# Attention scores in fp32 with the 64 keys stationary, queries moving, turned back for the softmax

### What is the reference?

```python
q_nope = jnp.einsum('bshd,hdc->bshc', q_nope, wkv_b[:, :NOPE])        # 128 per head
kv = rmsnorm(kv, kv_norm_w)                                           # 128, shared by the heads
scores = (jnp.einsum('bshc,btc->bsht', q_nope, kv)
          + jnp.einsum('bshr,btr->bsht', q_pe, k_pe)) / math.sqrt(QKD)   # q_pe, k_pe: 64, rotated
scores = jax.nn.softmax(scores + mask, axis=-1)                       # causal, 64 x 64 per sequence and head
out = jnp.einsum('bsht,btc->bshc', scores, kv)
out = jnp.einsum('bshc,hdc->bshd', out, wkv_b[:, NOPE:])
return out.reshape(bs, seq_len, H * VD) @ wo_w.T + wo_b
```

### Which lines change?

The queries' nope part and the rotated rope part are no longer split: both stay fp32, as do the keys. In the scores a sequence's 64 keys are stationary and 128 query columns (two heads of 64 tokens) move; the result has keys on its partitions, 64 of either sequence. The rope part's four operands (two heads by two sequences) use 64 rows and 64 columns of the array each. VectorE adds the causal mask, now turned, while it copies the result to SBUF, and four transposes turn the scores back before the softmax. The rope part is turned in four transposes of 128 columns, where two heads share a transpose. The rope projection of the next unit is cut in two halves, with the transposes of the scores between them.

```diff
             def turn_rope(g, u):
-                pe.wait_ge(s["rot_lo"], u + 1)
-                pe.wait_ge(s["k_lo"], g + 1)
-                for j in range(T2):
-                    out = b_rope[j][:].rearrange("p (n b h q) -> p n b h q", n=HU // 2, b=2, h=2)
-                    for h in range(HU):
-                        last = t_.transpose(out[:, h // 2, :, h % 2], rot_parts[:, j, h].bitcast(F32).rearrange("p x r -> p (x r)"),
-                                            ident[:].rearrange("p (b q) -> p b q", b=2))
-                last.then_inc(s["rot_turned"], 1)
+                pe.wait_ge(s["rot_ready"], u + 1)
+                pe.wait_ge(s["k_done"], g + 1)
+                turn(b_rope, lambda k: rot[:, k // 2, P * (k % 2):P * (k % 2) + P], HB // 2).then_inc(s["rot_turned"], 1)
...
+            def turn_scores(u):
+
+                pe.wait_ge(s["masked"], 2 * (u + 1))
+                turn(b_sc, lambda k: scT[:, P * k:P * k + P], HB // 2).then_inc(s["s_turned"], 1)
...
             def scores(g, u):
-                pe.wait_ge(s["q_lo"], 4 * (u + 1))
-                pe.wait_ge(s["qpe_done"], 2 * (u + 1))
-                pe.wait_ge(s["k_lo"], g + 1)
+                pe.wait_ge(s["q_done"], 4 * (u + 1))
+                pe.wait_ge(s["qpe_done"], u + 1)
+                pe.wait_ge(s["k_done"], g + 1)
                 pe.wait_ge(s["pT_lo"], u)
+                out = [bank[:, 0:HB // 2 * SEQ].rearrange("p (j m q) -> p j m q", j=T2, m=HU // 2) for bank in b_sT]
                 for j in range(T2):
-                    parts = b_s[j][:].rearrange("p (n x k) -> p n x k", x=2, k=SEQ)
-                    for n in range(HU):
-                        m, b = n // 2, n % 2
-                        out = parts[:, n].rearrange("p x k -> p (x k)")
-                        nope = keys_all[:, 0, j, b].rearrange("p x k -> p (x k)")
-                        rope = keys_all[:, 1, j, b].rearrange("p x k -> p (x k)")
-                        t_.matmul(out, qT_hi[:, m, 2 * j + b].rearrange("p h q -> p (h q)"), nope, start=n == 0, stop=False)
-                        t_.matmul(out, qT_lo[:, m, 2 * j + b].rearrange("p h q -> p (h q)"), nope, start=False, stop=False)
-                        t_.matmul(out, qpe[:, j, m, b].rearrange("p h q -> p (h q)"), rope, start=False, stop=False)
-                    t_.matmul(parts[:, :, 0], ident_b[:], causal[:].unsqueeze(1).broadcast_to([P, HU, SEQ]), start=False,
-                              stop=True).then_inc(s["scored"], 1)
+                    for h in range(2):
+                        for b in range(2):
+                            rows, tok = slice(SEQ * b, SEQ * b + SEQ), slice(SEQ * (2 * j + b), SEQ * (2 * j + b) + SEQ)
+                            t_.matmul(out[h][rows, j], keys_all[:, 0, j, b], qT[:, h::2, tok], start=j == 0, stop=False)
+                for j in range(T2):
+                    for h in range(2):
+                        for b in range(2):
+                            rows, of = slice(SEQ * b, SEQ * b + SEQ), slice(SEQ * h, SEQ * h + SEQ)
+                            mm = t_.matmul(out[h][rows, j], keys_all[of, 1, j, b], qpe[of, j, :, b], start=False,
+                                            stop=j == T2 - 1)
+                mm.then_inc(s["scored"], 1)
...
                     scores(g, u)
                     if n == 3 and has_next(g):
                         turn_keys(g + 1)
-                    if n < 3:
-                        rope_unit(g, n + 1, u + 1)
-                    elif has_next(g):
-                        rope_unit(g + 1, 0, u + 1)
+                    ahead = (g, n + 1) if n < 3 else (g + 1, 0)
+                    rope_half(*ahead, u + 1, 0)
+                    turn_scores(u)
+                    rope_half(*ahead, u + 1, 1)
```

On VectorE:

```diff
-            def q_part(n, u):
-                for h in range(HU):
-                    dve.wait_ge(s["q_hi"], 4 * u + 2 * (h // 2 + 1))
-                    v.scalar_tensor_tensor(qT_lo[:, h // 2, :, h % 2],
...
+            def mask(u):
+
+                dve.wait_ge(s["scored"], u + 1)
+                dve.wait_ge(s["s_turned"], u)
+                for h in range(2):
+                    v.tensor_tensor(scT[:].rearrange("p (n h q) -> p n h q", h=2, q=SEQ)[:, :, h],
+                                    b_sT[h][:, 0:HB // 2 * SEQ].rearrange("p (n q) -> p n q", q=SEQ),
+                                    causal[:].unsqueeze(1).broadcast_to([P, HB // 2, SEQ]), ALU.add).then_inc(s["masked"], 1)
+
             def shift(u):
 
                 dve.wait_ge(s["exped"], u)
-                for j in range(T2):
-                    dve.wait_ge(s["scored"], 2 * u + (j + 1))
-                    parts = b_s[j][:].rearrange("p (n x k) -> p n x k", x=2, k=SEQ)
-                    v.tensor_copy(sc[:, HU * j:HU * j + HU], parts[:, :, 1]).then_inc(s["copied"], 1)
-                    dve.wait_ge(s["copied"], 2 * u + (j + 1))
-                    v.tensor_tensor(sc[:, HU * j:HU * j + HU], parts[:, :, 0], sc[:, HU * j:HU * j + HU], ALU.add).then_inc(s["summed"], 1)
-                dve.wait_ge(s["summed"], 2 * (u + 1))
-                v.tensor_reduce(mx[:], sc[:], AX_X, ALU.max).then_inc(s["maxed"], 1)
+                dve.wait_ge(s["s_turned"], u + 1)
+                rows = b_sc[:].rearrange("p (n k) -> p n k", k=SEQ)
+                v.tensor_reduce(mx[:], rows, AX_X, ALU.max).then_inc(s["maxed"], 1)
                 dve.wait_ge(s["maxed"], u + 1)
-                v.tensor_tensor(sc[:], sc[:], mx[:].unsqueeze(2).broadcast_to([P, HB, SEQ]), ALU.subtract).then_inc(s["shifted"], 1)
+                v.tensor_tensor(sc[:], rows, mx[:].unsqueeze(2).broadcast_to([P, HB, SEQ]), ALU.subtract).then_inc(s["shifted"], 1)
...
             def slot(g, n, u):
+                if runs(g, n, 1):
+                    shift(u - 1)
                 if runs(g, n):
                     rotate(n, u)
                 if runs(g, n, 1):
                     invert(u - 1)
-                if runs(g, n):
-                    if n == 0:
-                        keys(g)
-                    q_part(n, u)
...
                 if runs(g, n):
                     if n == 0:
                         values(g)
-                    shift(u)
+                    mask(u)
```

More of the change, by code:

```diff
@@ L110, in __init__ @@
         self.cos, self.sin = kept("cos", [P, ROPE]), kept("sin", [P, ROPE])
-        self.ident_b, self.causal = kept("ident_b", [P, P], BF16), kept("causal", [P, SEQ], BF16)
+        self.causal = kept("causal", [P, SEQ])
         self.q_bias = kept("q_bias", [P, HEADS])
@@ L672, in stage_m @@
         wq_hi, wq_lo, wvo_hi, wvo_lo = mem.wq_hi, mem.wq_lo, mem.wvo_hi, mem.wvo_lo
-        q_bias, ident, ident_b, causal, cos, sin = mem.q_bias, mem.ident, mem.ident_b, mem.causal, mem.cos, mem.sin
+        q_bias, ident, causal, cos, sin = mem.q_bias, mem.ident, mem.causal, mem.cos, mem.sin
         z_in = load("z_in", [P, T2, ZW + ROPE])
@@ L685, in stage_m @@
         zT_hi, zT_lo = pair("zT", [P, KQ, T2 * P])
[L686 to L691, removed]
+        keys_all = sb("keys", [P, 2, T2, 2, SEQ])
+        qT = sb("qT", [P, HU, T2 * P])
+        qpe = sb("qpe", [P, T2, HU // 2, 2, SEQ])
+        scT = sb("scT", [P, T2 * HU * SEQ])
         pe_bias = load("pe_bias", [P, UNITS, PE_COLS])
@@ L695, in stage_m @@
         rot_b = sb("rot_b", [P, T2, PE_COLS])
-        rot_parts = sb("rot_parts", [P, T2, HU, 2, ROPE], F32R)
         HB = T2 * HU
@@ L709, in stage_m @@
         b_q = [b_q0, b_q1]
-        b_s = [b_s0, b_s1]
+        b_sT, b_sc = [b_s0, b_s1], b_s1
         b_w = [b_w0, b_w1]
@@ L713, in stage_m @@
         b_p = b_s0
-        b_rope = [b_t, b_s1]
+        b_rope = b_t
         s = sem_set("x1_loaded x1_biased tables x2_stored setup consts "
-                    "zq_turned zq_hi zq_lo k_turned k_hi k_lo kv_hi kv_lo rope_made rope_read rotated rot_ready rot_hi rot_lo "
-                    "rot_turned qpe_done q_made q_hi q_lo scored copied summed maxed shifted exped added inverted normed p_turned pT_hi pT_lo "
+                    "zq_turned zq_hi zq_lo k_turned k_done kv_hi kv_lo rope_made rope_read rotated rot_ready "
+                    "rot_turned qpe_done q_made q_done scored masked s_turned maxed shifted exped added inverted normed p_turned pT_hi pT_lo "
                     "pv oT_hi oT_lo oT_used x2_done")
@@ L780, in gpsimd @@
             q = nc.gpsimd
-            q.memset(ident_b[:], 0.0).then_inc(s["setup"], 1)
             q.memset(causal[:], 0.0).then_inc(s["setup"], 1)
[L783 to L787, removed]
+            pool.wait_ge(s["setup"], 1)
             for half in range(2):
@@ L790, in gpsimd @@
                 q.affine_select(out=causal[rows], in_=causal[rows], compare_op=ALU.is_ge, fill=-BIG, base=0,
-                                pattern=[[-1, SEQ]], channel_multiplier=1).then_inc(s["consts"], 1)
-            pool.wait_ge(s["consts"], 3)
+                                pattern=[[1, SEQ]], channel_multiplier=-1).then_inc(s["consts"], 1)
```

(98 more changed lines are left out.)

### What did one profiled run look like?

One profiled execution on the slowest core, in us unless ns is written; L12 is line 12 of the kernel. 1 busy time (PEld: TensorE's weight loads), 2 busy tenths in 40 slices (PEclk: granted clock), 3 DMA queues, 4 the chain that ended last, 5 costly groups with the idle time before them and its releaser, 6 DMA issues.

```text
span 1188.9 us, 21062 instructions
## 1 busy us (share of the span) xinstructions
PE 1148.2 (97%) x8033; PEld 1014.5 (85%) x8033; DVE 638.4 (54%) x1197; ACT 406.6 (34%) x795; POOL 360.9 (30%) x404
## 2 busy tenths in 40 slices
PE   4899999999999999999999999999999999999996
PEld 2576785899999999999999998889998989999895
DVE  1666566565566566556556556684443535445242
ACT  1555554333333333333333333451221313122130
POOL 1334371231321222132132223262332514234151
PEclk8899999999999999999999999999999999999998
DMA  9999921101001010100001002540010101001000
GB/s 356 369 421 417 385 71 37 40 2 58 2 22 35 0 57 0 40 17 22 35 0 57 0 36 69 164 160 17 20 36 1 37 0 35 18 18 37 1 19 18
DMA packets 37522, 93.02 MB, mean 78 GB/s; under 512 B 7587, under 2 KB 12086, under 8 KB 32982
## 3 DMA queue, kind: packets, MB, share of 16 engines
q1 hardware_dynamic: 37462, 92.22, 20.9%
HBM read 74.91 MB, written 17.30 MB: 78 GB/s over the span
## 4 chain that ended last, share of the span: by engine, by line
PE 92%; DVE 2%; SPq 1%; issue 1%; DMA 1%; POOL 1%; ACT 0%; DVEq 0%; POOLq 0%; ACTq 0%
PE b_z L43 6%; PE b_z L45 6%; PE b_z L44 6%; PE b_prob L43 5%; PE b_prob L45 5%; PE b_score L43 5%; PE b_prob L44 5%; PE b_score L45 5%; PE b_score L44 5%; PE b_read L43 3%; PE b_free L43 3%; PE b_read L45 3%; PE b_free L45 3%; PE b_read L44 3%; PE b_free L44 3%; PE b_z L1119 2%
## 5 line engine op out<-in xcount | busy, mean ns | idle before, releaser
L796 POOL TENSOR_TENSOR m_rot<-m_rot,m_rot_b 128x512 f32<-128x512 f32 x32 | 41.4, 1292 | 414.1 <-DVE m_rot_b L952 414.1
L1450 POOL TENSOR_TENSOR f_hT_lo<-f_h,f_hT_hi 128x512 fp32r<-128x512 f32 x64 | 89.5, 1399 | 92.2 <-ACT f_hT_hi L1493 87.2
L45 PE MATMUL b_z<-m_zT_hi,m_wq_hi 128*128 128x256 f32 x384 | 108.8, 283 | 0.0
L43 PE MATMUL b_z<-m_zT_lo,m_wq_hi 128*128 128x256 f32 x384 | 108.7, 283 | 0.0
L44 PE MATMUL b_z<-m_zT_hi,m_wq_lo 128*128 128x256 f32 x384 | 108.7, 283 | 0.0
L1549 DVE TENSOR_TENSOR f_h<-f_h 128x512 f32<-128x512 f32 x64 | 72.7, 1136 | 61.7 <-ACT f_h L1488 61.7
L922 DVE TENSOR_TENSOR m_oT_lo<-b_z,m_oT_hi 128x512 fp32r<-128x512 f32 x64 | 41.2, 686 | 68.1 <-ACT m_oT_hi L881 67.2
L958 DVE SCALAR_TENSOR_TENSOR m_qT_lo<-b_z,m_q_bias,m_qT_hi 128x256 fp32r<-128x256 f32 x128 | 56.0, 479 | 38.5 <-ACT m_qT_hi L857 37.9
L1493 ACT CAST f_hT_hi<-f_h 128x512 fp32r<-128x512 f32 x64 | 39.7, 621 | 103.4 <-DVE f_h L1549 103.4
L45 PEld LDWEIGHTS b_z<-m_zT_hi,m_wq_hi 128*128 128x128 f32 x384 | 72.8, 190 | 0.0
L44 PEld LDWEIGHTS b_z<-m_zT_hi,m_wq_lo 128*128 128x128 f32 x384 | 72.8, 190 | 0.0
(11 more groups left out here) (243 smaller groups left out, 3643.1 us busy)
## 6 DMA issues: line engine op xcount, KB each, us to landing
x_ctx_in<-ctx_rows_dram SPq DMA_DIRECT2D x16, 1024.0 KB, 9.6
x_ctxT<-ctx_turned_dram SPq DMA_DIRECT2D x15, 1024.0 KB, 9.8
z_scratch<-x_zbuf SPq DMA_DIRECT2D x16, 288.0 KB, 8.7
m_raw<-attn_raw_dram SPq DMA_DIRECT2D x6, 768.0 KB, 11.0
m_z_in<-z_scratch SPq DMA_DIRECT2D x8, 576.0 KB, 3.7
x_x_all<-x_dram SPq DMA_DIRECT2D x16, 256.0 KB, 9.8
x_scratch<-x_x_all SPq DMA_DIRECT2D x16, 256.0 KB, 9.2
m_x<-x_scratch SPq DMA_DIRECT2D x8, 512.0 KB, 3.6
```

The costliest lines, as they stand in the source:

```text
L43: nc.tensor.matmul(out, lh, rl, start=first, stop=False)
L45: return nc.tensor.matmul(out, lh, rh, start=False, stop=last)
L796: q.tensor_tensor(rot[:], rot[:], rot_b[:], ALU.add).then_inc(s["rot_ready"], 1)
L1450: g.tensor_tensor(hT_lo[:, 2 * n:2 * n + 2].rearrange("p m n -> p (m n)"), h[:, n % 2], hT_hi[:, 2 * n:2 * n + 2].bitcast(F32).rearrange(" ...
```

### What were the times without the change?

| | |
|---|---|
| median time of 3 runs | 1192.51 us |
| span of the profiled execution | 1188.9 us |
| the timed runs, one by one | 1191.86, 1192.58, 1192.51 us |
| TensorE busy with matmuls | 1148.2 us, 97% of the span, 8033 instructions |
| VectorE busy | 638.4 us, 54% |
| ScalarE busy | 406.6 us, 34% |
| GpSimd busy | 360.9 us, 30% |
| chain that ended last | TensorE 92%, VectorE 2% |
| granted TensorE clock from 360 to 700 us | 1.00 in every stretch asked for |

### Did it help?

New time over old: 0.9664, so faster.

The changed kernel takes 1152.8 us (median of 4 runs, 1150.69 to 1152.91) against 1192.55 us of the kernel before, measured beside it: a ratio of 0.9664, 95% interval 0.965 to 0.9678. It is 39.7 us faster, where 29 us were forecast, inside the range of 1151 to 1179 us but close to its fast end. The profiled span went from 1188.9 to 1148.8 us.

A forecast was written before the change was run, and what follows sets the result against it. The prediction took TensorE to bound the latent attention: 32 units times 1.0 us less 8 times 0.4 us gave 29 us saved, 1163 us, with a range of 1151 to 1179 us.

The forecast's parts named there:

- TensorE's queue alone counts: Latent attention: TensorE's records follow without a gap at full granted clock, so what leaves or enters its queue counts 32 times.
- four transposes of the rope part less and four of the scores more cancel: TensorE, per unit: rope transposes go from 0.88 to 0.44 us; the scores' four new transposes cost 0.44 us.
- the scores fall to 1.7 us: TensorE, per unit: scores with mask from 2.85 to about 1.7 us; nope about 0.95, rope 0.6 to 0.9 us.
- TensorE then waits 0.15 us for the mask in every unit: VectorE's mask ends at 520.6, TensorE's scores and half rope projection at 520.47, so TensorE waits 0.15 us a unit.
- the first unit of a group gets about 0.4 us less: VectorE has the values' lo part ahead of the mask there: about 0.4 us less gain, 8 times.
- the softmax stays out of the way: The softmax still has over 2 us of slack before its transposes.
- the forecast unit gain of 1.0 us: TensorE's next queries at 522.15 instead of 522.74, and 0.44 us of rope transposes gone: 1.0 us a unit.
- The way to a slower kernel: Scores: 64-wide pieces don't overlap, 32 records at 0.12 us take 3.8 us, 0.9 us more a unit: 1221 us; slower 0.10.

### Why was the prediction right, and where its sum fell short?

The main cause, shown: TensorE bounds the latent attention, and its scores became shorter, from 2.85 to 1.62 us in each of 32 units, because fp32 matmuls with 64 stationary columns share the array, two at a time for the nope part (the product over 128 channels) and four at a time for the rope part (the product over 64 rotated channels). The same matmuls in the same number and shapes, with those of the nope part all put on one half of the array's columns, so that the second sequence's products lose their place, took 1175.5 us instead of 1152.8. With those of the rope part all put on one quarter of the array the kernel took 1190.1 us, next to the 1194.0 us of the kernel before.

Point by point:

- That TensorE's queue alone counts: right. With four VectorE instructions a unit put back, 52.6 of the 91.4 us that VectorE had lost, the kernel took 1150.9 us, nothing more; with four transposes a unit added it took 13.0 us more than that.
- That four transposes of the rope part less and four of the scores more cancel: right, though four were priced at 0.44 us and took 0.36. The rope part's went from 0.79 to 0.36 us, and the rope projection with the scores' transposes in it from 2.24 to 2.69 us.
- That the scores fall to 1.7 us: right, 1.62 us were measured. The nope part was taken at 0.95 us from the cross attention's like product with twice the columns, and took about 1.0 us. The rope part was put at 0.6 to 0.9 us without a working, and took 0.6 us, the low end; that it fell into these bounds is in part luck. The page TensorEngine Tiling (Array Packing) of the Trainium skill says, under Tiling Modes, that the array can be two tiles of 128x64 or four of 64x64, and that different tiles can load weights and multiply in parallel. The runs with all pieces on one half and on one quarter agree: two nope matmuls (four records) then took 0.44 us instead of 0.22, and the rope part 1.9 us instead of 0.6.
- That TensorE then waits 0.15 us for the mask in every unit: this step missed. I had the mask end 2.95 us after the start of the scores; it ended 2.68 us after (478.23 to 480.91), and TensorE reached the transposes at 2.8 us, as forecast. Of the 0.27 us, 0.09 stand in no row: VectorE's lo part ended at 519.67 in the kernel before, which with twice 0.42 for the mask gives 520.51, where I wrote 520.6; with 520.51 the wait would have been 0.04 us. The rest is VectorE's pace: its instructions that follow each other start closer than their durations (the two of the mask 0.33 us apart, where the rows say 0.41), and I had added up the durations. The ordinary unit gained 1.26 us, not 1.0: 0.15 us from the wait, 0.08 us from the shorter scores, and the rest from small differences of the output projection.
- That the first unit of a group gets about 0.4 us less, as VectorE makes the values' lo part ahead of the mask: right, 0.33 us.
- That the softmax stays out of the way, with over 2 us of slack: right. In the unit shown GpSimd wrote the last probabilities by 487.53, and TensorE came to their transposes at 489.62.
- The ends were not in the sum. Counting 32 equal units gave the first one 1.0 us; it gained 3.1, because there the split of the rope part stood in TensorE's way: it waited 1.47 us for GpSimd's lo part and 1.26 us up to ScalarE's second copy of the turned rope part, and after the change 1.01 us for the single copy. From the last unit's start on, that unit included, 1.9 us were gained.
- The mis-sized terms add up: the forecast unit gain of 1.0 us against 1.26 is 8 us over 32 units, and the ends give some 2 us more; 29 forecast and about 40 measured.
- The way to a slower kernel, that 64-wide pieces would not overlap, did not come about. Its condition was built in two parts, one kernel each: without overlap of the nope part 22.7 us, and without that of the rope part 37.3 us were lost. Both at once, were they to add, would be 60 us and a kernel of about 1213 us, near the 1221 us that I had priced; that sum was not run.
- The prediction did not say what the order of TensorE's queue is worth. Turning the scores back at once, ahead of the next unit's rope projection, made the kernel 32 us slower, some three quarters of the 43.2 us that lay between the two kernels on that chip.

### What carries over to other kernels?

Where TensorE's queue sets the time, look for products whose stationary side is only 64 columns, or whose contraction is only 64 rows, and put neighbours of the queue on different halves or quarters of the array: here an fp32 matmul of 128 moving columns that costs 0.22 us alone cost 0.11 us in pairs and 0.06 us in fours, so that the scores in unsplit fp32, with the transposes behind them, took 1.98 us, where fp32r operands in two halves took 2.85. A round trip through another engine that such a form needs must be laid over other work of the same queue: here half a projection of 1.18 us hid a trip of 1.05 us (479.86 to 480.91), with 0.12 us to spare. When a wait is forecast to a tenth of a microsecond, take VectorE's pace from the distance of starts, not from the durations in the rows. When a row's wait is put down to an instruction that had ended well before, look for the one that ended just ahead: the 1.01 us put down to the queries were a wait for the rope part's copy.

### What was not expected of the hardware?

Matmuls on different halves of the array do not keep strictly behind each other. With the nope matmuls grouped by sequence, so that each group has one half of the columns, the second group's first matmul started at 488.16 beside the first group's third, ahead of the first group's fourth at 488.38, which stands before it in the program. The eight matmuls took six turns (2.11 us of scores) where eight without sharing took 2.49 us and the alternating order 1.62. A good order is thus worth 0.49 us a unit here, and a bad one still shares a little.

A change between matmuls of 128x64 and 64x64 pieces left a small gap in TensorE's weight loads, as in this row of the changed kernel's timeline, where the rope part starts. The matmuls' starts are 0.32 us apart there (511.62 and 511.94), where those of the nope part are 0.22:

```profile
511.94 0.14 PEld L1101 LDWEIGHTS b_turn<-m_qpe,m_keys 64*64 64x64 f32 x2 [0.17 <-issue]
```

The page TensorEngine Tiling (Array Packing) of the Trainium skill says, under Key Properties, that a change of the tiling mode drains the engine. The row is in keeping with it, with 0.17 us between the loads and about 0.1 us more between the matmuls; no run here took the change of mode away, so what it costs is not settled.
